# Four fused graph layers on one core: the first stage's last six steps leave the recurrent stage's slots, and the side work is dealt out anew

### Which function is being tuned?

```python
x = layernorm(x + prelu(adj @ (x @ W0) + b0, a))
x = layernorm(x + (adj @ (x @ W1) + b1))
# five rounds of message passing with a GRU cell, on the pattern of adj
A = (adj != 0); h = x
for l in range(5):
    agg = A^T @ (h @ Wg[l])
    r, z = sigmoid(agg Wr + h Ur + b), sigmoid(agg Wz + h Uz + b)
    n = tanh(agg Wn + b + r * (h Un + b))
    h = (1 - z) * n + z * h
x = layernorm(x + h * mask)
# five groups of the first 25 nodes: relu(N (x W1 ) + b1), relu(N (. W2) + b2), N the normalised adj
x = layernorm(x + fused)          # fused is zero outside the first 25 nodes
```

### What does the change do?

- `ALONE` becomes STEPS_A + 7 = 39: all 39 steps of stage one stand in front of the recurrent stage on every engine, and `piece_of`, `piece_a` and the second PSUM bank for `second_inner` go.
- The zeroing is POOL's alone: 16 memsets of one part each in slots `ZERO_AT`, behind POOL's z*h. ACT's 14 copies go.
- The degrees and the normalisation are cut smaller and put into other slots: 20 places in slots 3 to 67 instead of 9 in 6 to 13 and 90 to 97; the 13 copies of the groups' blocks go from DVE to ACT, one per step of stage one from step 17 on; the copy of the first group's block goes (it is used in place); the powers are seven of eight columns instead of 14 of four.
- The block store moves from slot 100 to 70, the 28 loads of m2 from 106 to 76; n2's ten loads become twenty of half the size, from slot 118 on instead of 138; the loads of stage three's weights start at slot 108 instead of 101.
- Stage one's preparation: group 1's and 2's loads go ahead of some weights; the second bias is prepared by POOL instead of DVE; the largest entry is found by one Abs on ACT and one reduction on DVE instead of two reductions; the scaling runs on DVE in steps 3 to 7 behind `sloped` instead of in one piece at the end of step 4; the transposes and products come one step later; the first adjacency and states two steps later; a one-element sigmoid in step 3 makes ACT load its second function table there.

```diff
-    ALONE, PIECES = STEPS_A + 1, 5
-    SLOTS_A = PIECES * (STEPS_A + 7 - ALONE)
+    ALONE = STEPS_A + 7
...
         @block.sync
             load_a(0)
+            load_bias(0, bias0, w_ld_bias)
             sp.dma_start(w0_sb[:, :], w0).then_inc(w_ld_w0, 16)
+            load_a(1)
             sp.dma_start(sc_raw[:, 0:3 * P]...).then_inc(w_ld_raw, 16)
-            load_a(1)
+            load_a(2)
+            load_bias(1, bias1, w_ld_bias1)
...
+                    for q0 in (0, PAIRS_ALL // 2):
+                        q1 = q0 + PAIRS_ALL // 2
+                        in_n2.append((n2v[r:r + SIZES[g], q0:q1, r:r + SIZES[g]],
+                                      an[g][:, 2 * q0 + par:2 * q1:2, :]))
...
         @block.gpsimd
+            def second_bias():
...
+                pool.wait_ge(w_ld_bias1, 16)
...
+                nc.gpsimd.tensor_copy(v4(kn[r0:r1, :]), four(b, r0, r1)).then_inc(w_bias1, 1)
...
+            second_bias()
             def step_a(k, has):
+                if has(1) or has(5):
+                    scales(k, has)
                 if has(1):
-                    scales(k, has)
                     apply_x1(k)
-            def piece_a(part, k, has):
-                if part == 3 and has(5):
-                    scales(k, has)
             def zeros(t):
                 w = B * SLOTS // ZERO_PARTS
+                if t in ZERO_AT:
+                    i = ZERO_AT.index(t)
+                    pad, zero = (m2, m2_zero) if i < ZERO_PARTS else (n2, n2_zero)
+                    part = i % ZERO_PARTS
+                    if i == 0:
+                        pool.wait_ge(a_x2, STEPS_A)
+                    nc.gpsimd.memset(pad[:, part * w:(part + 1) * w], 0.0).then_inc(zero, 1)
...
         @block.scalar
+            def sizes():
+                act.wait_ge(w_ld_raw, 16 * 3)
+                nc.scalar.activation(w_size[:, :], sc_raw[:, 0:(2 * 3 + L) * P], ACT.Abs).then_inc(w_size_s, 1)
+            def group_blocks(i):
+                g, r0, ni, i0, c0, nj, j0 = CUTS[i]
+                nc.scalar.activation(ca[g][:, r0:r0 + ni, c0:c0 + nj], a25[:, i0:i0 + ni, j0:j0 + nj], ACT.Copy)\
+                  .then_inc(l3_cut, 1)
-            def zeros(t):
-                        nc.scalar.activation(pad[:, part * w:(part + 1) * w], pad[:, 0:w], ACT.Copy).then_inc(zero, 1)
...
         @block.tensor   (slot_b)
-                        pe.wait_ge(a_yT1, STEPS_A - 2)
+                        pe.wait_ge(a_yT1, STEPS_A)
...
-L3_AT = (6, 9, 11, 13, 90, 91, 93, 95, 97)
-AN_AT = 100
-ZERO_M2, ZERO_N2, ZERO_ACT = 31, 51, (1, 2, 3, 4, 5, 13, 14)
-M2_LOAD, M2_PER = 106, 1
-N2_LOAD, N2_PER = 138, 1
+L3_AT = (3, 4, 8, 9, 13, 14, 32, 33, 44, 45, 46, 47, 48, 49, 52, 53, 64, 65, 66, 67)
+POW_AT = (15, 16, 17, 19, 27, 28, 30)
+AN_AT = 70
+ZERO_AT = (31, 45, 46, 50, 51, 65, 66, 70, 71, 85, 86, 90, 91, 105, 106, 110)
+M2_LOAD, M2_PER = 76, 1
+N2_LOAD, N2_PER = 118, 1
```

More of the change, by code:

```diff
@@ L187, in graph_stack_kernel @@
         rest = prep(1)
+        gate_table = prep(1)
         prep = pieces(v1)
@@ L192, in graph_stack_kernel @@
         cmp_a = v2[:, 0:sum(SQ)]
+        a25 = adj25[:, :].rearrange("s (i j) -> s i j", i=NODES)
+        ca = [a25] + [cmp_a[:, SQ_OFFS[g]:SQ_OFFS[g] + SQ[g]].rearrange("s (i j) -> s i j", i=SIZES[g])
+                      for g in range(1, NG)]
         tile = pieces(m2)
@@ L824, in _ @@
             run_a(act, step_a, weights)
-            def piece_a(part, k, has):
-                if part == 2 and has(3):
-                    transposed_y1(k)
-                if part in (0, 4) and has(7):
-                    apply_x2(k, (0, 1) if part == 0 else (2, 3))
-            def zeros(t):
-                w = B * SLOTS // ZERO_PARTS
-                for at, pad, zero in ((ZERO_M2, m2, m2_zero), (ZERO_N2, n2, n2_zero)):
-                    if t - at in ZERO_ACT:
-                        part = 1 + ZERO_ACT.index(t - at)
-                        act.wait_ge(zero, 1)
-                        nc.scalar.activation(pad[:, part * w:(part + 1) * w], pad[:, 0:w], ACT.Copy).then_inc(zero, 1)
             def support_out(k):
@@ L1170, in step_a @@
                     sloped(k)
+                weights(k)
                 if has(5):
@@ L1215, in weights @@
                     first_x()
-            run_a(dve, step_a, weights)
-            def piece_a(part, k, has):
-                if part == 0 and has(5) and k > ALONE:
-                    second_sum(k - 1)
-                if part == 2 and has(5):
-                    second_stats(k)
-                    second_moments(k)
+                if k == CUT_FROM - 1:
+                    diagonal()
+            run_a(dve, step_a, lambda k: None)
             def slot_b(at, t):
@@ L1451, in _ @@
             run_a(pe, step_a, weights)
-            def piece_a(part, k, has):
-                if part == 1 and has(3):
-                    second_inner(k)
-                if part == 3 and has(4):
-                    second_outer(k)
             W2 = 2 * SLOTS
@@ L1600 @@
 BIAS_ROWS, BIAS_K = 32, 96
-PRODUCTS, FIRST_X = 6, 14
-L3_DEG, L3_AN, L3_POWS = 6, 12, 14
-L3_AT = (6, 9, 11, 13, 90, 91, 93, 95, 97)
-POW_AT = (27, 28, 30, 39, 47, 48, 50, 59, 67, 68, 70, 79, 87, 88)
-AN_AT = 100
-ZERO_PARTS = 8
-ZERO_M2, ZERO_N2, ZERO_ACT = 31, 51, (1, 2, 3, 4, 5, 13, 14)
-M2_LOAD, M2_PER = 106, 1
-N2_LOAD, N2_PER = 138, 1
-V_LOAD = 101
-L3_LOADS = 4 * sum(len(r) for r in RUNS) + 2 * NG
+PRODUCTS, FIRST_X = 7, 16
+CUT_FROM = 17
+L3_DEG, L3_AN = 6, 21
+L3_AT = (3, 4, 8, 9, 13, 14, 32, 33, 44, 45, 46, 47, 48, 49, 52, 53, 64, 65, 66, 67)
+POW_AT = (15, 16, 17, 19, 27, 28, 30)
+AN_AT = 70
+ZERO_PARTS = 8
+ZERO_AT = (31, 45, 46, 50, 51, 65, 66, 70, 71, 85, 86, 90, 91, 105, 106, 110)
+M2_LOAD, M2_PER = 76, 1
+V_LOAD = 108
+N2_LOAD, N2_PER = 118, 1
+L3_LOADS = 4 * sum(len(r) for r in RUNS) + 4 * NG
+CUTS = []
+for _g in range(1, NG):
+    _r = 0
+    for _i0, _ni in RUNS[_g]:
+        _c = 0
+        for _j0, _nj in RUNS[_g]:
+            CUTS.append((_g, _r, _ni, _i0, _c, _nj, _j0))
+            _c += _nj
+        _r += _ni
 _INS = ['x', 'adj', 'nodemask', 'L0_gnn_W', 'L0_gnn_bias', 'L0_gnn_prelu_a', 'L1_gnn_weight', 'L1_gnn_bias',
```

205 lines of the change are left out of this document (102 added, 103 removed).

### What did one profiled run look like?

The page is one execution under the profiler, slowest core; times in us unless marked ns, Lnnn a source line. Parts: engine busy times, 40 slices in busy tenths (PEclk is TensorE's granted clock), DMA queues, the critical chain, the costliest instruction groups (busy, mean ns, idle before and its releaser), DMA issues.

```text
span 1022.8 us, 19394 instructions
## 1 busy us (share of the span) xinstructions
PE 956.1 (93%) x6010; PEld 577.0 (56%) x6010; DVE 824.9 (81%) x2094; ACT 777.0 (76%) x1323; POOL 738.9 (72%) x831
## 2 busy tenths in 40 slices
PE   5899998889999999999999989999999999989894
PEld 5899997444444444444554444455555445558783
DVE  5799998787778887897899799789879887965555
ACT  2588887677788888888888868788887877865552
POOL 2578889555688887888898778879878886974201
PEclk9999999999999999999999999999999999999997
DMA  5243442233543374456437534964653494450121
GB/s 163 84 125 109 141 129 32 51 73 52 101 78 78 57 150 78 63 94 116 83 53 145 96 52 81 171 122 61 125 117 60 92 135 75 74 100 12 31 61 30
DMA packets 295338, 90.72 MB, mean 89 GB/s; under 512 B 222447, under 2 KB 295108, under 8 KB 295236
## 3 DMA queue, kind: packets, MB, share of 16 engines
q1 hardware_dynamic: 295236, 89.49, 44.9%
HBM read 28.67 MB, written 8.81 MB: 37 GB/s over the span
## 4 chain that ended last, share of the span: by engine, by line
PE 67%; DVE 9%; ACT 8%; issue 8%; POOL 5%; DMA 2%; SPq 1%; POOLq 0%; DVEq 0%; ACTq 0%
PE psum L1472 14%; PE psum L1477 14%; PE psum L1473 14%; PE psum L1410 10%; PE psum L1504 5%; PE psum L1552 2%; PE psum L1585 2%; DVE shared L1280 2%; DMA shared<-shared 2%; ACT shared L889 2%; POOL shared L724 1%; PE psum L1571 1%; PE psum L1408 1%; ACT shared L871 1%; PE psum L1435 1%
## 5 line engine op out<-in xcount | busy, mean ns | idle before, releaser
L724 POOL TENSOR_TENSOR shared<-shared 128x512 f32<-128x512 f32 x160 | 203.3, 1270 | 26.3 <-ACT shared L918 26.2
L678 POOL TENSOR_TENSOR shared<-shared 128x512 f16<-128x512 f32 x128 | 149.4, 1167 | 72.4 <-ACT shared L871 72.2
L1472 PE MATMUL psum<-shared,wh_hi 128*128 128x512 f16 x480 | 182.3, 380 | 15.4 <-ACT shared L889 10.8
L1477 PE MATMUL psum<-shared,wx_hi 128*128 128x512 f16 x480 | 182.1, 379 | 9.7 <-DVE shared L1292 9.7
L1472 PE MATMUL psum<-shared,wx_hi 128*128 128x512 f16 x480 | 181.9, 379 | 0.0
L1473 PE MATMUL psum<-shared,wx_lo 128*128 128x512 f16 x480 | 181.9, 379 | 0.0
L1477 PE MATMUL psum<-shared,wh_hi 128*128 128x512 f16 x480 | 181.9, 379 | 0.0
L1473 PE MATMUL psum<-shared,wh_lo 128*128 128x512 f16 x480 | 181.9, 379 | 0.0
L1266 DVE SCALAR_TENSOR_TENSOR shared<-psum,bhn,shared 128x512 f32<-128x512 f32 x160 | 119.8, 749 | 69.4 <-ACT shared L889 67.0
L918 ACT ACTIVATE shared<-psum,brz,unscale 128x512 f32<-128x512 f32 x160 | 123.7, 773 | 40.0 <-PE psum L1477 39.9
L853 ACT ACTIVATE shared<-psum 128x512 f16<-128x512 f32 x160 | 95.5, 597 | 64.6 <-PE psum L1504 64.6
(11 more groups left out here) (178 smaller groups left out, 1746.5 us busy)
## 6 DMA issues: line engine op xcount, KB each, us to landing
m<-in_adj_dram SPq DMA_DIRECT2D x32, 256.0 KB, 3.0
m<-in_x_dram SPq DMA_DIRECT2D x32, 256.0 KB, 3.5
adjr<-in_adj_dram SPq DMA_DIRECT2D x32, 256.0 KB, 3.1
out_dram<-x SPq DMA_DIRECT2D x8, 768.0 KB
shared<-shared SPq DMA_TRANSPOSE x192, 3.1
out_dram<-shared SPq DMA_DIRECT2D x32, 50.0 KB
v<-in_L_gnn_W_dram SPq DMA_DIRECT2D x10, 128.0 KB, 2.8
x3q<-x SPq DMA_DIRECT2D x16, 50.0 KB
```

Source lines behind the costliest of these rows:

```text
L678: nc.gpsimd.tensor_tensor(HT_LO[s % 2], HT[s][:, :], HT_HI[s % 2], ALU.subtract).then_inc(b_htl, 1)
L724: nc.gpsimd.tensor_tensor(ZH[s % 2][:, :], ZW[s % 2][:, :], HT[s][:, :], ALU.mult).then_inc(b_zh, 1)
L1472: mm(dst, w_h[:, col:col + P], h[:, :], start=start, stop=False)
L1477: return mm(dst, w_h[:, col:col + P], lo[:, :], start=False, stop=stop)
```

### What were the times without the change?

| what | value |
|---|---|
| runs, median (lowest to highest) | 1023.65 us (1021.09 to 1024.59) |
| the profiled execution | 1024.64 us, of which the span of its instructions is 1022.8 us |
| PE busy | 956.1 us (93%) |
| DVE, ACT, POOL busy | 824.9, 777.0, 738.9 us |
| chain that ended last | PE 67%, DVE 9%, ACT 8%, issue 8%, POOL 5%, DMA 2% |
| granted TensorE clock, mean | 0.990 |

### What did the forecast say?

PE was taken as the bound, at 4.333 us per recurrent item. The terms, -18.0 + 14.5 - 8.0 + 1.5 - 4.9 - 2.75 - 7 + 1 = -23.65, took 1024.64 to 1001.0, stated as 1000.5 us on the median's scale; range 990 to 1014.

### Faster or slower?

Run time went down by 2.4%.

The changed kernel takes **998.66 us** (median of four runs, 997.52 to 1002.06) against 1023.88 for the kernel before beside it: ratio 0.9764, 95% interval 0.9734 to 0.9794. Run again on another occasion it gave 999.93 us and 0.9760 (0.9733 to 0.9788). 1000.5 was predicted. The profiled execution took 999.19 us, its span 997.4.

The account below looks back on a forecast made before the run.

Parts of the forecast that it names:

- Term 1: Items 0 to 29 of the recurrent stage: stage one's pieces leave the slots and their excess goes, -18.0 us.
- Term 2: Stage one's tail, now exposed before the first message pass: 12.8 us of chain plus 1.7 for one clock fall, +14.5.
- Term 3: Zeroing in the recurrent stage: ACT's 14 copies go, -8.0 us; POOL's added memsets and powers cost +1.5.
- Term 4: Normalisation in the recurrent stage, cut into small pieces at slots with room on DVE: 5.4 us goes, 0.5 stays, -4.9.
- Term 5: n2's loads late in the recurrent stage, issued in halves: 3.25 us goes, 0.5 stays, -2.75.
- rival C: Recurrent stage: m2's and n2's block loads hold up the transposes, making the kernel slower, 1049 us; chance 0.03.
- Term 6: Stage one's head: less load waiting, second bias off DVE, scaling spread, -7 us; ACT's new work in stage one, +1.
- A: Stage one's tail costs six full steps, 27.4 us instead of 14.5, so 1013.4 us; chance 0.11.
- B: Recurrent stage: POOL becomes late and half of its 24.5 us of added work reaches PE, 1011.3 us; chance 0.10.
- D: Items 0 to 29: the excess is the recurrence's own start; 16 of the 18.0 us stays, 1016.5 us; chance 0.05.

Follow-up runs that it names:

- tail alone: The kernel before, with only the last six steps of stage one moved ahead of the recurrent stage: 1021.07 us, ratio 0.9964.
- busy array: The changed kernel with 20 matmuls nobody reads in PE's idle time before the first message pass: 996.63 us, ratio 0.9727.
- three together: The changed kernel with two late normalisation shifts, pieces at slots' ends (two moved to slots 68, 69) and n2's loads skipping slots 122 to 125: 990.86 us.

### Why was the prediction right, point by point?

- **Term 1 (-18.0)** measured -17.7 between P1 and P30. The tail alone shows the split: 16.6 were the pieces. Item 16 kept 0.58 us, a wait for a transpose.
- **Term 2 (+14.5)** measured +14.7. The chain was right: the first message pass came 27.25 us after step 31's first transpose where "some 27" stood, 12.6 more than before against 12.8. The clock was taken once, at 1.7, from 3.4 us of half-speed work for which no row stands; behind the first message's wait the slow passes took 5.0 us (178.88 to 183.88) and cost 2.1, by the busy array. It fell twice, at about 163 us (0.83 in 162 to 164, 0.50 behind) and in PE's idle stretch ahead of the first message pass (0.74 in 176 to 178); the first fall slowed two groups of products and left the chain no longer than it was worked out. The prediction said that by the rule of the Trainium skill ("TensorE: Matmul & The Clock Gate", Part 1) the sum would take the fall twice. The trace of the changed kernel agrees with that; the row of 1.00 behind a wait of the same 2.60 us before does not.
- **Term 3 (-8.0 and +1.5)**: ACT's part was right in size. POOL's was not: in three together, with the pieces out of the way, the memsets left every item of slots 32 to 67 at 4.33 to 4.42 us, and of the items where the powers stand only item 16 is late. What hides them is what was named. POOL's idle time before its low halves, 72.4 us in the earlier trace rows, is still 57.2 with the memsets added:

```profile
L707 POOL TENSOR_TENSOR shared<-shared 128x512 f16<-128x512 f32 x128 | 148.2, 1157 | 57.2 <-ACT shared L901 57.1
L700 POOL MEMSET m<- 128x848 f32 x8 | 6.4, 804 | 0.0
```

- **Term 4 (-4.9)** is the step that failed in size. The 5.4 went, but the pieces took back 3.9 us at the items of their slots (P30 to P66 takes 160.77 against the 156.67 of three together), not 0.5. "In small pieces at slots with room on DVE" took a piece's cost from its size. It was the rest of POOL's instruction, less the 0.95 us or so for which DVE had room. The earlier trace rows held the hint: 3.15 us for four blocks of 81, 49, 36 and 36 elements.
- **A term that was missing**: items 39, 59 and 79 were 0.85, 0.85 and 1.22 us long in excess before, with one of the old powers on POOL ahead of z*h two slots earlier; after, 0.15 or less at the first two and 0.51 at the third, 2.2 us in all (in its second profile item 59 has 0.34). The tail alone, which keeps the old powers, still has 0.73, 0.85 and 1.21. That the powers were the cause was not tried alone. This and term 3 made up for term 4, so the stretch from P30 to P66 came out near the forecast for partly wrong reasons.
- **Term 5 (-2.75)** measured -1.6: 3.1 gained where n2's loads stood, 1.5 lost where they stand now. In its second profile the changed kernel lost nothing there (P96 to P138 183.97, before 183.95), so what rival C feared is between nothing and 1.5 us here, and the longest wait for a DMA seen in it is the 1.27.
- **Term 6 (-7 and +1)** measured -8.3. The order of loads holds 2.7, the spread scaling 3.4 with its clock; the rest, some 2.2 with the second bias in it, was not tried alone, and 1.3 of it can be one execution's. No cost of ACT's 13 small copies is seen: steps 12 to 31 took 85.97 us, before 86.79.
- **What was not forecast**: the last stretch, P141 to the end, took 1.5 us less with the same work. The changed kernel's second profile has 119.8 us behind the last item's products where the first has 117.6, so that gain can be luck, and with the head's 2.3 beyond its term it is what put the total below the forecast.
- **Rivals.** A: the tail measured 14.7, not 27.4. B fell with the zeroing, C stayed small, and D fell with the tail alone.

### What carries over to other kernels?

Moving work out of a full pipeline pays only what it frees minus what it exposes; here the two were equal (16.6 and 16.1 us in the tail alone), and 6 us of what was exposed were the program order of one engine and the clock behind it, which two activations in each of four slots mended. An idle stretch of PE can have slow passes behind it, here 2.1 us, which are to be charged to it. A small DVE operation with two SBUF inputs should be put where POOL is idle or only writes, or where DVE has room, since beside POOL's work it cost the rest of POOL's instruction (1.18 us) and not its own (0.43 or less).

### What did the runs show of the hardware that was not expected?

The clock in the last stage differs between executions of kernels that have the same last stage. Windows of PE from 880 to 980 us, of the busy array, the changed kernel and the three together:

```profile
880.00:980.00 100.00, 91.68 (x607) 1.00 0.18 45
```

```profile
880.00:980.00 100.00, 93.28 (x601) 0.98 0.21 47
```

```profile
880.00:980.00 100.00, 93.04 (x593) 0.95 0.17 44
```

With 1.00, 0.98 and 0.95 the rest of the span behind the last item's products took 116.9, 117.6 and 120.5 us. That is 4 us, more than most edits here are worth, and in this profiled execution it hides part of the gain of three together. The changed kernel itself, profiled twice, had 0.98 and 0.97. What decides it was not tried.
